# Output weights fetched and split before the output part begins, in buffers that the layer part has finished with

**Trace summary.** One profiled execution on the slowest core, in us unless ns is written; L12 is line 12 of the kernel. 1 busy time (PEld: TensorE's weight loads), 2 busy tenths in 40 slices (PEclk: granted clock), 3 DMA queues, 4 the chain that ended last, 5 costly groups with the idle time before them and its releaser, 6 DMA issues. The chain is left out here.

```text
span 3290.1 us, 56058 instructions
## 1 busy us (share of the span) xinstructions
PE 2968.0 (90%) x17225; PEld 2621.3 (80%) x17225; DVE 2792.0 (85%) x3284; ACT 2343.7 (71%) x4713; POOL 1962.6 (60%) x1210
## 2 busy tenths in 40 slices
PE   2646677999999999999999999999999999799998
PEld 2636556889898989898988889898988879677776
DVE  8937889999999999998999999999999963377776
ACT  5648898979788888879797978888888730133333
POOL 0035988777676767676777777676767640033443
PEclk9877788999999999999999999999999999899999
DMA  1264544676666666676666676666667575611111
GB/s 41 78 224 135 180 153 163 213 259 222 231 222 234 240 223 248 214 255 217 251 220 245 219 255 212 233 228 231 246 217 262 201 259 198 218 52 54 53 53 59
DMA packets 231620, 634.78 MB, mean 193 GB/s; under 512 B 18464, under 2 KB 109856, under 8 KB 230688
## 3 DMA queue, kind: packets, MB, share of 16 engines
q1 hardware_dynamic: 231328, 631.25, 54.4%
HBM read 574.30 MB, written 56.89 MB: 192 GB/s over the span
## 5 line engine op out<-in xcount | busy, mean ns | idle before, releaser
L953 POOL TENSOR_TENSOR la_y<-la_y,la_z 128x1024 f32<-128x1024 f32 x512 | 1231.3, 2408 | 638.4 <-DVE la_z L1415 630.8
L1405 DVE TENSOR_TENSOR_SCAN la_ps_d<-la_da,la_ps_d 128x1024 f32<-128x1024 f32 x512 | 1170.8, 2287 | 82.4 <-PE la_ps_d L1665 49.6
L1120 ACT ACTIVATE la_da<-la_dt,la_a 128x255 f32<-128x255 f32 x2048 | 869.9, 502 | 0.8 <-DVE la_ps_d L1405 0.3
L1108 ACT ACTIVATE la_dts<-la_dtx_t,la_bc_tok 128x512 f32<-128x512 f32 x1024 | 682.1, 718 | 53.8 <-PE la_ps_d L1665 40.6
L1415 DVE TENSOR_TENSOR la_z<-la_ps_d,ff_heads 128x1024 f32<-128x1024 f32 x512 | 623.5, 1218 | 23.4 <-POOL la_y L953 4.4
L1665 PE MATMUL la_ps_d<-la_ident,la_dts 128*128 128x128 f32 x4096 | 552.7, 280 | 87.7 <-DVE la_z L1415 36.2
L1665 PEld LDWEIGHTS la_ps_d<-la_ident,la_dts 128*128 128x128 f32 x4096 | 485.3, 144 | 152.6 <-issue 76.2
L1689 PE MATMUL la_ps_p<-la_u_t,la_ring 128*128 128x256 f32 x2032 | 491.2, 389 | 24.2 <-DVE la_t L1444 16.9
L1680 PE MATMUL la_ps_q<-la_e_hi,la_x_hi 128*128 128x384 f32 x2048 | 482.3, 357 | 13.6 <-DMA la_e_lo<-wlo_scratch 7.6
L1689 PEld LDWEIGHTS la_ps_p<-la_u_t,la_ring 128*128 128x128 f32 x2032 | 385.5, 196 | 72.5 <-issue 23.1
L1680 PE MATMUL la_ps_q<-la_e_lo,la_x_hi 128*128 128x384 f32 x2048 | 442.7, 337 | 0.0
(11 more groups left out here) (299 smaller groups left out, 3160.4 us busy)
## 6 DMA issues: line engine op xcount, KB each, us to landing
la_e_hi<-whi_scratch SPq DMA_DIRECT2D x246, 768.0 KB, 4.3
la_e_lo<-wlo_scratch SPq DMA_DIRECT2D x246, 768.0 KB, 5.8
la_ring<-in_w_in SPq DMA_DIRECT2D x127, 512.0 KB, 4.7
ff_heads<-c_scratch SPq DMA_DIRECT2D x128, 256.0 KB, 5.9
la_ring<-in_w_out SPq DMA_DIRECT2D x64, 512.0 KB, 5.9
whi_scratch<-la_e_hi SPq DMA_DIRECT2D x32, 384.0 KB, 2.3
wlo_scratch<-la_e_lo SPq DMA_DIRECT2D x32, 384.0 KB, 3.3
ff_h<-h_scratch SPq DMA_DIRECT2D x17, 512.0 KB, 3.7
```

What stands on the lines that cost most here:

```text
L953: G.tensor_tensor(y[:, ch], y[:, ch], z[:, s % 2], ALU.add).then_inc(y_added, 1)
L1108: A.activation(dts[:, t % 2, j], dtx_t[:, j, half * HP:(half + 1) * HP], ACT.Copy, scale=bc_tok[:, slot, j, n:n + 1]).then_inc(dts_ready, 1)
L1120: A.activation(da[:, t % DA_SLOTS, i, 1:T], dt[:, slot, c, 1:T], ACT.Exp, scale=a_w[:, c, n:n + 1])\
L1405: V.tensor_tensor_scan(ps_d[:, s % 2], da[:, s % DA_SLOTS].rearrange("p i t -> p (i t)"), ps_d[:, s % 2], 0.0, ALU.mult, ALU.add).then_inc ...
```

**Old kernel.**

- median of 3 runs: 3287.17 us (3286.55 to 3288.47)
- profiled execution's own time: 3291.89 us
- span of the profile: 3290.1 us
- PE busy: 2968.0 us (90%)
- DVE busy: 2792.0 us (85%)
- ACT busy: 2343.7 us (71%)
- POOL busy: 1962.6 us (60%)
- mean granted TensorE clock: 0.961 of full
- DMA traffic: 634.78 MB, mean 193 GB/s

**Reference program.**

```python
h = tok(x)                              # (16, 256, 512), structured kernel sums
h = h + mamba(layernorm(h))             # the "layer part": scans over 256 tokens
y = layernorm(h)                        # 16 experts; w is (tokens, 16) routing weights
def mix(proj):
    pe = jnp.einsum('nc,ech->neh', y, proj)     # proj (16, 512, 128)
    return jnp.einsum('ne,neh->nh', w, pe)
q, k, v = mix(q_proj), mix(k_proj), mix(v_proj)
ao = softmax(causal(q @ k.T / sqrt(128))) @ v
out = jnp.einsum('enh,ehc->nc', jnp.einsum('ne,nh->enh', w, ao), o_proj)   # o_proj (16, 128, 512)
return h + out
```

**Change tried.** The buffers of the scans become views of one allocation, `early`. It is given back while the program is traced, and `o_hi`, `o_lo` and a new buffer `aside` are laid over the same memory, as buffers that both parts see; the residual's buffer `h1` takes over `u_t`, and `now` takes over the weight ring. In the tail, after the scans and gates have ended, SyncE issues one eighth of `w_o` (512 KB) in each of eight steps, then experts 2 and 3 of batch 15 in four pieces of 768 KB, then batch 0's residual and batch 1's q, k, v. ScalarE rounds the eighths between the attention steps of batch 0, and GpSimd computes the rests after it has made the masks. The experts 4 and 5 of batch 15 are loaded into the two slots when experts 0 and 1 have been mixed. The output part no longer loads or splits `w_o`; its waits for the masks are nearer to their use, and the identity is made first.

```diff
-        ring = sb("la_ring", [P, RING, KC * 2 * P])
+        ring = now_out[:].rearrange("p (k n) -> p k n", k=RING)
...
+        u_t = h1[:].rearrange("p (s k t) -> p s k t", s=2, k=KC)
+        log1p, gate, t1, xs = (early[:, DI * T * n:DI * T * (n + 1)].rearrange("p (i t) -> p i t", i=DI) for n in range(4))
...
+        o_raw = early[:, 4 * DI * T:8 * DI * T]
+        aside = aside[:].rearrange("p (e a k n) -> p e a k n", e=2, a=2, k=KC)
...
+        def expert(m, e):
+
+            if set_aside(m, e):
+                return aside[:, e - ASIDE[0], 0], aside[:, e - ASIDE[0], 1]
+            return e_hi[:, e % 2], e_lo[:, e % 2]
+
         def load_then(m, g):
 
-            e = g // TJ + 2
+            e = g // TJ + (4 if isinstance(m, int) and m == LAST and g < TJ * ALONE else 2)
...
+            def load_aside(e, a):
+                scratch = (whi_scratch, wlo_scratch)[a]
+                sp.dma_start(expert(LAST, e)[a].rearrange("p k n -> p (k n)").bitcast(F32), scratch[e])\
+                    .then_inc(aside_loaded[e - ASIDE[0]], 16)
+
+            def load_o(part):
+                if part >= 4:
+                    sp.wait_ge(raw_loaded[part % 4], raw_total[part % 4] + 16 * (part // 4))
+                cols = slice(part * O_PART, (part + 1) * O_PART)
+                sp.dma_start(o_raw[:, cols], io["w_o"][:, cols]).then_inc(raw_loaded[part % 4], 16)
...
+                    since = (b - BATCH) * STEPS + s - QS - 1 if isinstance(b, int) else -1
+                    if since == 0:
+                        sp.wait_ge(gated, 2 * BATCH)
+                    if 0 <= since < O_PARTS:
+                        load_o(since)
+                    elif 0 <= since - O_PARTS < 4:
+                        load_aside(ASIDE[(since - O_PARTS) // 2], (since - O_PARTS) % 2)
+                    elif since == O_PARTS + 4:
+                        sp.wait_ge(h1_stored, 16 * BATCH)
+                        sp.dma_start(h1[:, 0:TJ * D].rearrange("p (j d) -> p j d", j=TJ),
+                                     h1_scratch[bass.ds(0, 1)].rearrange("o (j p) d -> (o p) j d", p=P))\
+                            .then_inc(ahead_loaded, 16)
+                        sp.dma_start(now_out[:, TJ * W3:2 * TJ * W3].rearrange("p (j n) -> p j n", j=TJ),
+                                     qkv_scratch[bass.ds(1, 1)].rearrange("o (j p) n -> (o p) j n", p=P))\
+                            .then_inc(ahead_loaded, 16)
...
+            for part in range(O_PARTS):
+                pool.wait_ge(split_hi, 2 * E + part + 1)
+                cols = slice(part * O_PART, (part + 1) * O_PART)
+                G.tensor_tensor(o_lo[:, cols], o_raw[:, cols], o_hi[:, cols].bitcast(F32), ALU.subtract)
...
-            for step in (first_qk_t, first_exponentials, first_scaled, first_prob_t, first_head):
+            for parts, step in (((0, 1), first_qk_t), ((2, 3), first_exponentials), ((), first_scaled),
+                                ((4, 5), first_prob_t), ((6, 7), first_head)):
+                for part in parts:
+                    high_o(part)
                 step()
...
-            sp.sem_inc(now_loaded[0], 16)
-            load_o(0)
-            load_h1(bass.ds(0, 1), bass.ds(0, 1))
-            for e in range(EL, E, EL):
-                load_o(e)
-            load_now(bass.ds(1, 1), 1)
+            sp.sem_inc(now_loaded[0], 16)
+            sp.sem_inc(now_loaded[1], 16)
+            sp.sem_inc(h1_loaded, 16)
...
-            for e in range(E):
-                place_o(e)
...
-            for e in range(E):
-                place_o_rest(e)
...
+        with ExitStack() as first:
+            early = first.enter_context(nc.sbuf_tensor("la_early", [P, 2 * experts * width + 12 * width], F32))
+        o_hi = ctx.enter_context(nc.sbuf_tensor("ff_o_hi", [P, experts * width], F32R))
+        o_lo = ctx.enter_context(nc.sbuf_tensor("ff_o_lo", [P, experts * width], F32R))
+        aside = ctx.enter_context(nc.sbuf_tensor("la_aside", [P, 12 * width], F32R))
```

More of the change, by code:

```diff
@@ L356, in _, with layer_stage @@
                 last.then_inc(sums_ready, 1)
-def layer_stage(nc, io, w, heads, h0_scratch, c_scratch, h1_scratch, qkv_scratch, whi_scratch, wlo_scratch):
+def layer_stage(nc, io, w, heads, early, o_hi, o_lo, aside, h1, now_out, h0_scratch, c_scratch, h1_scratch, qkv_scratch, whi_scratch, wlo_scratch):
     LF = 4
@@ L411, in layer_stage @@
     HEAD_AT = (2, 4, 7, 9)
+    ASIDE = (2, 3)
+    O_PARTS = 8
     with ExitStack() as ctx:
@@ L450, in layer_stage @@
         res = sb("la_res", [P, TJ, D])
[L451 to L456, removed]
+        u_t = h1[:].rearrange("p (s k t) -> p s k t", s=2, k=KC)
+        log1p, gate, t1, xs = (early[:, DI * T * n:DI * T * (n + 1)].rearrange("p (i t) -> p i t", i=DI) for n in range(4))
+        t2 = early[:, 4 * DI * T:5 * DI * T].rearrange("p (i t) -> p i t", i=DI)
         dt_lr = sb("la_dt_lr", [P, T])
@@ L460, in layer_stage @@
         c_t = sb("la_c_t", [NS, T])
-        dt = sb("la_dt", [P, 2, DI, T])
+        dt = early[:, 5 * DI * T:7 * DI * T].rearrange("p (s i t) -> p s i t", s=2, i=DI)
         dtx = t2
-        dtx_t = sb("la_dtx_t", [P, TJ, ED])
-        dts = sb("la_dts", [P, 2, TJ, HP])
+        dtx_t = early[:, 7 * DI * T:8 * DI * T].rearrange("p (j n) -> p j n", j=TJ)
+        dts = early[:, 8 * DI * T:9 * DI * T].rearrange("p (s j n) -> p s j n", s=2, j=TJ)
         c_all = heads[:].rearrange("p a t -> p (a t)").rearrange("p (k n t) -> p k n t", k=2, n=BG)
         da = sb("la_da", [P, DA_SLOTS, HALF, T])
-        z = sb("la_z", [P, 2, HALF, T])
-        y = sb("la_y", [P, DI, T])
+        z = early[:, 9 * DI * T:10 * DI * T].rearrange("p (s i t) -> p s i t", s=2, i=HALF)
+        y = early[:, 10 * DI * T:11 * DI * T].rearrange("p (i t) -> p i t", i=DI)
         ones = y[:, 0, 0:P]
@@ L580, in layer_stage @@
         now_loaded = sem("la_now_loaded")
+        aside_loaded = [sem(f"la_aside_loaded{k}") for k in range(2)]
+        ahead_loaded = sem("la_ahead_loaded")
         first_pe = sem("la_first_pe")
@@ L651, in last_of, with set_aside @@
             return place(LAST, g) if both(m, g) else place(m, g)
+        def set_aside(m, e):
+            return isinstance(m, int) and m == LAST and e in ASIDE
+        def expert(m, e):
+            if set_aside(m, e):
+                return aside[:, e - ASIDE[0], 0], aside[:, e - ASIDE[0], 1]
+            return e_hi[:, e % 2], e_lo[:, e % 2]
         def load_then(m, g):
-            e = g // TJ + 2
+            e = g // TJ + (4 if isinstance(m, int) and m == LAST and g < TJ * ALONE else 2)
             if g % TJ < TJ - 1 or both(m, g) and m == BEFORE:
@@ L696, in layer_stage @@
         raw_turn = [raw_slot[:h].count(raw_slot[h]) for h in range(2 * E)]
+        raw_total = [16 * raw_slot.count(n) for n in range(4)]
+        O_PART = E * D // O_PARTS
         def raw_before(h):
@@ L800, in load_expert @@
                         sp.wait_ge(split_stored[k], 32 * (2 * E // 4))
+                elif isinstance(m, int) and m == LAST and e > 1:
+                    sp.wait_ge(mixed, last_of(m, e - 4) + 1)
                 else:
@@ L915, in _ @@
             sp.wait_ge(c_stored, 16 * BATCH)
+            sp.wait_ge(ahead_loaded, 32)
         @block.gpsimd
@@ L1271, in first_head, with high_o @@
                 A.activation(head_hi, ps_h[3][:, 0:T], ACT.Copy).then_inc(first_act, 1)
+            def high_o(part):
+                act.wait_ge(raw_loaded[part % 4], raw_total[part % 4] + 16 * (part // 4 + 1))
+                cols = slice(part * O_PART, (part + 1) * O_PART)
+                A.activation(o_hi[:, cols], o_raw[:, cols], ACT.Copy).then_inc(split_hi, 1)
             def high(h):
@@ L1673, in mix @@
                     pe.wait_ge(xlo_ready, TJ * (m + 1))
-                if j == 0 and not (both(m, g) and m == LAST):
-                    pe.wait_ge(qw_loaded[e % 2], 32 * (E // 2 * m + e // 2 + 1))
+                if j == 0 and set_aside(m, e):
+                    pe.wait_ge(aside_loaded[e - ASIDE[0]], 32)
+                elif j == 0 and not (both(m, g) and m == LAST):
+                    late = len(ASIDE) // 2 if isinstance(m, int) and m == LAST and e > ASIDE[-1] else 0
+                    pe.wait_ge(qw_loaded[e % 2], 32 * (E // 2 * m + e // 2 + 1 - late))
                 after(pe, added, place(m, g) - 1)
                 first = True
-                for a, v in ((x_hi, e_hi), (x_hi, e_lo), (x_lo, e_hi)):
+                hi, lo = expert(m, e)
+                for a, v in ((x_hi, hi), (x_hi, lo), (x_lo, hi)):
                     for k in range(KC):
-                        last = M(ps_q[:, g % 2, 0:W3], a[:, slot, k, j], v[:, e % 2, k],
+                        last = M(ps_q[:, g % 2, 0:W3], a[:, slot, k, j], v[:, k],
                                  start=first, stop=(a is x_lo and k == KC - 1))
@@ L1947, in _, with attention_stage @@
             iterations(pe, body)
-def attention_stage(nc, io, w, heads, h1_scratch, qkv_scratch, out):
```

(44 more changed lines are left out.)

**Outcome.** Change in run time: -0.49%.

The changed kernel takes 3270.85 us (median of 5 runs, 3269.54 to 3273.42) against 3287.17 us before (median of 5, 3284.86 to 3289.45): 16.3 us less, a ratio of 0.9951 with a 95% interval of 0.994 to 0.9963. The profiled execution took 3269.92 us.

The account below looks back on a forecast made before the run. TensorE was taken to set the pace, losing idle time and a lower clock behind it. 8 + 6.9 + 5.3 + 2.3 - 1 = 21.5 us off 3287.2 gave 3265.7; predicted 3265.5 us, range 3259 to 3273.

Parts of the forecast that it names:

- The last experts: Tail's last six experts: with two set aside and two loaded earlier, only the gap before expert 1 stays; 8 us gained.
- The start of the output part: TensorE's 10.88 us wait there: first product can start near 2857.5 instead of 2864.4, engines being free at about 2857.2; 6.9 us.
- The wait for the next batch's q, k, v and the lower clock: Output part's start: the 5.29 us wait goes whole, 5.3 us; half of about 4.6 us of slow clock goes, 2.3 us.
- The added loads: Joint experts' time: loads share it, and the two experts' pieces double the 182 GB/s for four steps; 1 us lost.
- The split in idle time of ScalarE and GpSimd: Tail: splitting the output weights falls into time when ScalarE and GpSimd are nearly idle; no cost counted.

**Why the prediction was right in direction and range, and its gain a third too large.**

The forecast was 21.7 us off the time, from 3287.2 to 3265.5 us with a range of 3259 to 3273; 16.3 us were measured, 3270.85 us. The main cause of the gain is that most of TensorE's waiting at two places is gone, and with it matmuls at a lower clock behind the waits: at the start of the output part 13.5 us went, and in the last experts of the tail 8.2 us. A new wait, ahead of both, took 3.9 us of it away.

- **The last experts, where two slots for weights refill more slowly than TensorE mixes, forecast 8 us.** From the end of the wait before expert 1 of batch 15 to the last matmuls of the layer part the trace shows 29.97 us before and 21.77 after: 8.2 us. With only the early loading of two experts taken out again, the stretch took 29.18 us and the kernel 3279.15, 8.3 more than the changed one. The step held: two slots refilled more slowly than TensorE mixed. Some 1.5 us of its size hang on the clock behind the remaining wait: where that stayed at full, the stretch took 20.23 us.
- **The start of the output part, forecast 6.9 us for the first product.** From the last matmuls to the first product 11.74 us became 5.52, so 6.2. The forecast started the first product 0.3 us after the engines' meeting; it came 1.0 us after GpSimd's first instruction there, so this term was 0.7 us too large.
- **The wait for the next batch's q, k, v and the lower clock, forecast 5.3 + 2.3 us.** From the first product to the first score product 14.25 us became 6.99, so 7.3. The size held; the forecast named the wait and not what made it. It was not the transfer's own: with these loads put back into the output part, but the weights left early, it was 0.86 us instead of 5.29. And with the weights put back and the q, k, v left early, TensorE waited 3.66 us in its place for VectorE, whose first sums stood behind the sixteen subtractions of the weights. Two queues, one of transfers and one on VectorE, both held up by the weights, lay over each other. With the weights put back into the output part the trace lost 11.4 us at the boundary against the changed kernel, and 3.8 came back in the tail, where GpSimd no longer subtracted; the kernel took 3278.2 us, 7.35 more than the changed one.
- **The added loads, forecast 1 us lost.** They cost nothing that the traces show: in the changed kernel with most of GpSimd's subtractions moved later, TensorE was busy for 50.00 of 50.00 us at full clock while DMA moved 321 GB/s, where the kernel before moved 182. The 1 us counted for them made up by luck for part of what the next term lacked.
- **The split in idle time of ScalarE and GpSimd, forecast as free. This is the step that failed.** GpSimd was idle, but its subtractions of 128x1024 held up VectorE: a 128x384 addition went from 0.56 to 2.69 us and a small multiplication from 0.17 to 1.56. VectorE's sums of the experts came late, TensorE waited 2.03 us for them and then ran at a lower clock. The stretch from the first score operation to expert 1 grew from 57.23 to 61.13 us, 3.9. With GpSimd's third and later subtractions made to wait until the attention's operations were done, and all else as it was, both operations took 0.56 and 0.17 again, the stretch took 57.12, and the kernel 3269.01 us.

That last run shows that the subtractions on GpSimd held VectorE up, and not the DMA traffic or the rounding on ScalarE, both of which were there still. What it was in VectorE and GpSimd that collided no run shows by itself. The Trainium skill, page SBUF — State Buffer, section "Who interferes with whom", says that a VectorE instruction with two inputs in SBUF contends with a GpSimd instruction that reads SBUF, and that `tensor_scalar` may too, in a mode that takes both ports, while `tensor_reduce` does not; whoever is second is blocked until the other has ended. The trace agrees with that rule: the addition with two SBUF inputs and the multiplication were stretched, the multiplication ended with GpSimd's second subtraction (2766.53 and 2766.52 us), and the reduction between them kept its 0.29 us.

The terms as shown by the traces add up to 8.2 + 6.2 + 7.3 - 3.9 = 17.8 us, where the forecast's gave 21.5: 3.9 less for the subtractions, 1.0 less at the start of the output part, 0.2 more in the last experts, and 1.0 more as the loads cost nothing. With the 0.25 us that the rest of the output part differs they are 17.5. The median moved 16.3; the remaining 1.2 us lies within the spread of the runs, 4.6 us for the kernel before. The two profiled executions alone would mislead: their spans differ by 22.0 us, but 4.5 of that had arisen before the first of the new transfers, and the time up to there varied by 5.6 us among the changed kernel and its four variants, which do the same work in it. How much of the 3.9 us a given run loses also varies: in two variants of the changed kernel that kept its subtractions (without the two experts set aside, and with the next batch loaded late) the stretch took 59.29 and 59.50 us, 2.1 to 2.3 more than before. They had the same wait, 2.04 and 2.01 us, but the granted clock in the 4.4 us after it was 1.00, against 0.64 in the changed kernel. So some 2 us are the wait's, and 1.9 the clock's, which did not always come.

Not settled is how much of the contention's cost the timed medians bear: removing it gained 1.8 us between medians taken in different sessions, 3.3 by the ratios, and 4.0 in that stretch of the traces.

**What to carry to other kernels.**

Work put on an idle engine is free only if it shares nothing with the engine that the critical one waits for: look at the durations of the neighbour's instructions, not only at the idle engine's row, and place the work beside instructions that don't collide. When a wait ends with a transfer, ask what is queued in front of it and what the other engines are doing meanwhile; moving the named transfer alone may win little, and moving the load in front nearly all. Here the stretch behind the first product took 14.25 us before, 12.47 with the transfer moved and the weights not, 7.39 with the weights moved and the transfer not, and 6.99 with both. Compare two traces from a mark close to the part that changed, since a drift that arose earlier can be as large as a term of the sum.

**What the runs showed of the hardware that was not expected.**

- A VectorE addition of 128x384 with both inputs in SBUF took 2.69 us beside GpSimd's 128x1024 subtractions and 0.56 us without them; a 128x2 multiplication took 1.56 instead of 0.17. The reductions beside the subtractions kept their 0.29 and 0.41 us, and a `scalar_tensor_tensor` of 128x384 with one input in PSUM and one in SBUF took 0.62 us both beside two such subtractions (at 2759.65 us in the kernel with the others moved later) and without them.
- A wait of about 2 us had no fixed price in clock. After the wait for VectorE in the joint experts, 2.03 us in the changed kernel and 2.04 in the one without experts set aside, the next 4.4 us ran at a granted clock of 0.64 in the first and 1.00 in the second (us, busy PE, PEld, DVE, ACT, POOL, granted clock, DMA share, GB/s):

```profile
2767.11:2771.50 4.39, 4.39 (x17) 4.39 (x18) 1.09 (x2) 0.45 (x2) 0.00 (x0) 0.64 0.24 98
```

```profile
2769.73:2774.10 4.37, 4.37 (x25) 4.37 (x26) 1.09 (x2) 0.45 (x2) 0.00 (x0) 1.00 0.23 94
```

- The same holds for the wait before expert 1. After it the changed kernel ran matmuls at half clock (four of them, 128x384, covered 1.48 us), and the kernel with the later subtractions ran on at full clock (0.86 us). Rows of the latter:

```profile
2823.74 0.98 PE L1743 MATMUL la_ps_q<-la_e_hi,la_x_hi 128*128 128x384 f32 x4 [2.09 <-DMA la_e_lo<-wlo_scratch]
2824.55 0.86 PE L1743 MATMUL la_ps_q<-la_e_lo,la_x_hi 128*128 128x384 f32 x4
```

- In the kernel with the later subtractions DMA moved 321 GB/s over 50 us beside uninterrupted matmuls without delaying a joint expert, where the kernel before moved 182.
